# Unread TensorE products between stages, halved score steps and a new step order, in an eight-core transformer kernel

### Which function is being tuned?

```python
x = x + attn(_layernorm(x), ...)                # 16 heads of 8, full attention over 256 tokens
x = x + six_layers(_layernorm(x), ...)          # DEPTH 6, 16 heads of 64, WINDOW 32
x = x + state_space(_layernorm(x), ...)         # short convolution, chunked scan, gated norm
x = x + two_layers(_layernorm(x), ...)          # DEPTH 2, 8 heads of 64, WINDOW 64

def _layernorm(x, axis=-1, eps=1e-05):
    m = jnp.mean(x, axis=axis, keepdims=True)
    v = jnp.var(x, axis=axis, keepdims=True)
    return (x - m) / jnp.sqrt(v + eps)

# one layer of the six
qkv = shift_tokens(x) @ Wqkv                    # 128 -> 3 * 1024
q, k = rotary(l2norm(q) * qs), rotary(l2norm(k) * ksc)
sim = einsum('bhwie,bhwje->bhwij', bq, bk2) * 8.0   # windows of 32, each sees itself and the one before
x = x + (softmax(where(mask, -max, sim)) @ bv2) @ Wo
a, gate = split((layernorm(shift_tokens(x)) * g + bln) @ W1 + b1)
x = x + (a * gelu(gate)) @ W2 + b2
```

### What does the change do?

Three things are changed. First, `scores_32`, the score step of the six-layer stage, is cut into two steps of 8 heads each: the first writes the mask and heads 0 to 7, the second heads 8 to 15, and only the second signals `s_full`. Second, `keep_busy` takes the bank as an argument and is called in waits of TensorE between the stages, in the first block of each layer stage (`u == 0`), in the layer norm of the last block (`m == c.N - 1`), and in the state-space module. Third, the step orders of all four engines in the six-layer stage (`"lb"`) are rewritten; most primes rise by one because the table is also cut at another point of the cycle. The order of the two-layer stage (`"ld"`) stays.

```diff
--- before.py
+++ after.py
@@ -47,19 +47,20 @@
 ORDER = {
     "lb": {
         "pe": """
-            D0.1'' P0.0' D0.2'' P0.1' V0.0' Q0.0 R1.0' Q0.1 R1.1' V0.1' R1.2' R1.3' Q0.2 O0.0' S1.0' Q0.3
-            O0.1' Q0.4 W0.0' P1.0' P1.1' V1.0' Q0.5 V1.1' O1.0' Q1.0 O1.1' R0.0 W1.0' Q1.1 N0.0' R0.1 Q1.2
-            R0.2 R0.3 Q1.3 B0.0' S0.0 F0.0' F0.1' F0.2' D0.0' Q1.4 Q1.5""",
+            R1.2'' R1.3'' Q0.2' O0.0'' S1.0'' O0.1'' S1.1'' Q0.3' W0.0'' P1.0'' Q0.4' V1.0'' P1.1'' Q0.5' V1.1''
+            O1.0'' Q1.0' O1.1'' R0.0' W1.0'' Q1.1' N0.0'' R0.1' Q1.2' R0.2' R0.3' Q1.3' B0.0'' S0.0' F0.0''
+            S0.1' F0.1'' F0.2'' Q1.4' D0.0'' Q1.5' D0.1'' P0.0' D0.2'' P0.1' V0.0' Q0.0 R1.0' R1.1' V0.1' Q0.1""",
         "act": """
-            g0.1'' g0.2'' e0.0' e0.1' v1.0' p0.0' h0.0 p0.1' v1.1' q0.0 r1.0' q0.1 r1.1' r1.2' r1.3' q0.2
-            o0.0' o0.1' q0.3 e1.0' e1.1' p1.0' p1.1' v0.0 v0.1 o1.0' q1.0 o1.1' x0.0' q1.1 r0.0 r0.1 q1.2 r0.2
-            r0.3 q1.3 n0.0' g0.0'""",
+            h0.0' p0.1'' q0.0' v1.1'' r1.0'' r1.1'' q0.1' r1.2'' r1.3'' q0.2' o0.0'' o0.1'' q0.3' e1.0'' p1.0''
+            e1.1'' p1.1'' v0.0' o1.0'' v0.1' q1.0' o1.1'' x0.0'' r0.0' q1.1' r0.1' q1.2' r0.2' r0.3' q1.3'
+            n0.0'' g0.0'' g0.1'' g0.2'' e0.0' e0.1' p0.0' v1.0'""",
         "dve": """
-            y0.0'' h0.0 n0.0' n0.1' r0.0 n0.2' n0.3' r0.1 r0.2 m1.0' m1.1' r0.3 n1.0' n1.1' n1.2' n1.3' r1.0
-            x0.0' l0.0' r1.1 k0.0' r1.2 r1.3 e0.0' m0.0 m0.1 e0.1' e0.2'""",
+            n0.0''' n0.1''' r0.0'' n0.2''' n0.3''' r0.1'' r0.2'' m1.0''' m1.1''' r0.3'' n1.0''' n1.1''' n1.2'''
+            n1.3''' r1.0'' x0.0''' l0.0''' r1.1'' k0.0''' r1.2'' r1.3'' e0.0''' m0.0'' e0.1''' m0.1'' e0.2'''
+            y0.0''' h0.0'""",
         "pool": """
-            m0.1' a0.3' t0.0' m0.2' m0.3' s0.0'' a1.0' a1.1' a1.2' i1.0' a1.3' m1.0' m1.1' m1.2' m1.3' a0.0
-            a0.1 a0.2 i0.0 m0.0""",
+            a1.0''' a1.1''' a1.2''' i1.0''' m1.0''' m1.1''' a1.3''' m1.2''' m1.3''' a0.0'' a0.1'' a0.2'' i0.0''
+            m0.0'' m0.1'' a0.3'' m0.2'' m0.3'' s0.0''' t0.0''""",
     },
     "ld": {
         "pe": """
@@ -1160,25 +1161,37 @@
                 return last
 
 
-            def finish(done):
+            def keep_busy(n, bank):
+
+                for _ in range(n):
+                    mm(bank[:, 0:P], ident[:], ident[:])
+
+
+            def wait_normed(stats, root, normed):
+                keep_busy(4, proj[1])
+                pe.wait_ge(s.ln_stats, stats)
+                keep_busy(6, proj[1])
+                pe.wait_ge(s.rstd_ready, root)
+                keep_busy(4, proj[1])
+                pe.wait_ge(s.e_ready, normed)
+
+
+            def finish(done, root):
+                keep_busy(3, proj[1])
                 pe.wait_ge(s.xT_ready, done)
                 turn_tiles(turn[0], lambda t: xT[:, t * P:(t + 1) * P]).then_inc(s.e_turned, 1)
-                pe.wait_ge(s.e_ready, 2 * done)
+                wait_normed(2 * done, root, 2 * done)
                 turn_tiles(turn[1], lambda t: ln_h[:, t, :]).then_inc(s.e_back, 1)
 
-            def keep_busy(n):
-
-                for _ in range(n):
-                    mm(sc[1][:, 0:P], ident[:], ident[:])
 
             pe.wait_ge(s.id_in, 16)
-            keep_busy(8)
+            keep_busy(8, sc[1])
             pe.wait_ge(s.x_in, 16)
             turn_tiles(turn[0], lambda t: xin[:, t, :]).then_inc(s.e_turned, 1)
-            keep_busy(6)
+            keep_busy(6, sc[1])
             pe.wait_ge(s.e_ready, 1)
             turn_tiles(turn[1], lambda t: ln_h[:, t, :]).then_inc(s.e_back, 1)
-            keep_busy(3)
+            keep_busy(3, sc[1])
             pe.wait_ge(s.e_out, 1)
 
             pe.wait_ge(s.a_in, 64)
@@ -1248,7 +1261,8 @@
             mm(proj[0][:, 0:(T - 1) * P], a_wo[:], oT[:, 0, 0:(T - 1) * P])
             pe.wait_ge(s.a_o, T)
             mm(proj[0][:, (T - 1) * P:T * P], a_wo[:], oT[:, 0, (T - 1) * P:T * P]).then_inc(s.a_acc, 1)
-            finish(1)
+            finish(1, 2)
+            keep_busy(6, ops)
             pe.wait_ge(s.x_ready, 1)
 
             def layers(c):
@@ -1270,6 +1284,8 @@
                         pe.wait_ge(c.h_top, u // TS + 1)
                         pe.wait_ge(c.h_bot, u // TS + 1)
                     job = u * c.J + j
+                    if u == 0 and j >= 2:
+                        keep_busy(4, ops)
                     if job >= 2:
 
                         u2, i = (job - 2) // c.J, (job - 2) % c.J
@@ -1283,6 +1299,8 @@
 
 
                 def turn_qk(u, t, j):
+                    if u == 0 and j == 0:
+                        keep_busy(8, ops)
                     pe.wait_ge(c.roped, u * QK + j + 1)
                     take_turn(j % 2, c.qk_stored, u * QK + j + 1)
                     for i in range(4):
@@ -1311,23 +1329,25 @@
                     last.then_inc(c.s_full, 1)
 
 
-                def scores_32(u, t, _):
-                    if u >= 1:
-                        pe.wait_ge(c.o_ready, c.G * u)
-                    pe.wait_ge(c.qk_stored, (u + 1) * QK)
-                    for n in range(P // QB):
-                        for i in range(2):
-                            r, lo = slice(HD * i, HD * (i + 1)), HD * i + (QB if n or t % 2 else 0)
-                            mm(sc[i][QB * n:QB * (n + 1), :], identb[r, lo:lo + QB], mask[r, 0, :], stop=False)
+                def scores_32(u, t, i):
+                    if i == 0:
+                        if u >= 1:
+                            pe.wait_ge(c.o_ready, c.G * u)
+                        pe.wait_ge(c.qk_stored, (u + 1) * QK)
+                        for n in range(P // QB):
+                            for k in range(2):
+                                r, lo = slice(HD * k, HD * (k + 1)), HD * k + (QB if n or t % 2 else 0)
+                                mm(sc[k][QB * n:QB * (n + 1), :], identb[r, lo:lo + QB], mask[r, 0, :], stop=False)
                     b, cols = tile_of(t)
-                    for h in range(c.H):
+                    for h in range(i * c.H // 2, (i + 1) * c.H // 2):
                         r = slice(HD * (h % 2), HD * (h % 2) + HD)
                         for n in range(P // QB):
                             first = cols.start + QB * (n - 1)
                             last = mm(sc[h % 2][QB * n:QB * (n + 1), (h // 2) * 2 * QB:(h // 2 + 1) * 2 * QB],
                                       qT[r, h // 2, t * P + QB * n:t * P + QB * (n + 1)],
                                       kT[r, h // 2, b, first:first + 2 * QB], start=False)
-                    last.then_inc(c.s_full, 1)
+                    if i == 1:
+                        last.then_inc(c.s_full, 1)
 
 
                 def turn_p_32(u, t, i):
@@ -1403,12 +1423,18 @@
 
 
                 def ln_turn(m, _):
+                    if m == c.N - 1:
+                        keep_busy(4, ops)
                     pe.wait_ge(c.h_top2, m + 1)
                     pe.wait_ge(c.h_bot2, m + 1)
                     turn_tiles(acc, lambda t: fT[:, m % B, 1 + P * t:1 + P * t + P], TS).then_inc(c.ln_turned, 1)
 
 
                 def ln_back(m, _):
+                    if m == c.N - 1:
+                        keep_busy(5, ops)
+                        pe.wait_ge(c.ln_stats, m + 1)
+                        keep_busy(4, ops)
                     pe.wait_ge(c.ln_ready, m + 1)
                     turn_tiles(acc, lambda t: ln_h[:, t, :], TS).then_inc(c.ln_back, 1)
 
@@ -1445,10 +1471,12 @@
 
 
             pe.wait_ge(s.m_in, 96)
+            keep_busy(5, proj[1])
             pe.wait_ge(s.m_x, 1)
             turn_tiles(turn[0], lambda t: xT[:, t * P:(t + 1) * P]).then_inc(s.e_turned, 1)
-            pe.wait_ge(s.e_ready, 3)
+            wait_normed(3, 3, 3)
             turn_tiles(turn[1], lambda t: ln_h[:, t, :]).then_inc(s.e_back, 1)
+            keep_busy(3, proj[1])
             pe.wait_ge(s.e_out, 2)
             for t in range(T):
                 last = mm(acc[:, t * M_HEADS:(t + 1) * M_HEADS], xnT[:, t * P:(t + 1) * P], m_win[:, M_DT:M_DT + M_HEADS])
@@ -1535,6 +1563,13 @@
                     initial(b)
             pe.wait_ge(s.m_L_st, B * M_HEADS)
 
+            keep_busy(6, proj[1])
+            pe.wait_ge(s.m_g, T)
+            keep_busy(4, proj[1])
+            pe.wait_ge(s.m_ssr, T)
+            keep_busy(5, proj[1])
+            pe.wait_ge(s.rstd_ready, 4)
+            keep_busy(3, proj[1])
             pe.wait_ge(s.m_yn, T)
             for j in range(2):
                 for t in range(T):
@@ -1544,10 +1579,12 @@
                 pe.wait_ge(s.m_yT_st, j + 1)
                 last = mm(acc[:], m_wout[:, j, :], m_yT[:, j, :], start=(j == 0), stop=(j == 1))
             last.then_inc(s.m_acc, 1)
-            finish(2)
+            finish(2, 5)
+            keep_busy(6, ops)
 
             layers(ld)
 
+            keep_busy(5, proj[1])
             pe.wait_ge(s.m_x, 2)
             turn_tiles(turn[0], lambda t: xT[:, t * P:(t + 1) * P]).then_inc(s.fin_t, 1)
```

### Where does the old version spend its time?

One profiled execution on the slowest core, in us unless ns is written; L12 is line 12 of the kernel. 1 busy time (PEld: TensorE's weight loads), 2 busy tenths in 40 slices (PEclk: granted clock), 3 DMA queues, 4 the chain that ended last, 5 costly groups with the idle time before them and its releaser, 6 DMA issues.

```text
span 755.5 us, 24447 instructions; the slowest of 8 cores (745.2 to 755.5 us)
## 1 busy us (share of the span) xinstructions
PE 641.2 (85%) x10028; PEld 443.0 (59%) x10036; DVE 505.1 (67%) x1067; ACT 405.4 (54%) x727; POOL 416.0 (55%) x767
## 2 busy tenths in 40 slices
PE   6995789989999898999899989989668647898884
PEld 5773256666666566666666656657437414565663
DVE  4675477878787767787778776874345454766742
ACT  3672255747566556566666556656245123566552
POOL 3001586767777776777766866674045036556520
PEclk9898589999999999999999999999879677999996
DMA  7300511131323221422232221111040020000000
GB/s 147 97 2 13 169 40 45 42 76 41 112 55 105 79 73 46 114 71 82 69 91 67 86 77 46 46 37 45 2 111 1 0 92 2 1 1 1 2 1 14
DMA packets 35214, 41.53 MB, mean 55 GB/s; under 512 B 6520, under 2 KB 19872, under 8 KB 35104
## 3 DMA queue, kind: packets, MB, share of 16 engines
q1 hardware_dynamic: 34672, 39.91, 20.0%
q10 hardware_dynamic: 432, 0.07, 0.1%
HBM read 22.13 MB, written 0.26 MB: 30 GB/s over the span
## 4 chain that ended last, share of the span: by engine, by line
PE 64%; DVE 18%; ACT 7%; issue 6%; POOL 5%; DMA 0%; DVEq 0%; POOLq 0%; ACTq 0%
PE proj L1155 17%; PE sc L1155 11%; PE acc L1155 10%; PE turn L1155 6%; PE ops L1155 5%; PE turn L1289 4%; PE turn L1388 3%; PE turn L1337 2%; DVE ssq L956 2%; DVE rcs L962 2%; PE turn L1216 2%; DVE rcs L963 2%; DVE a_nmax L900 2%; PE acc L1159 2%; ACT pbuf L638 1%
## 5 line engine op out<-in xcount | busy, mean ns | idle before, releaser
L1155 PE MATMUL proj<-wqkv,hT 128*128 128x512 f32 x336 | 187.8, 652 | 15.2 <-DVE rcs L963 8.9
L584 POOL TENSOR_TENSOR rcs<-rcs 128x512 f32<-128x512 f32 x112 | 141.7, 1271 | 80.6 <-DVE rcs L963 79.3
L597 POOL TENSOR_TENSOR rcs<-rcs,inv 128x512 f32<-128x512 f32 x112 | 114.9, 1049 | 1.6
L956 DVE TENSOR_REDUCE ssq<-region 128x8 f32<-128x512 f32 x112 | 75.8, 677 | 51.6 <-ACT region L696 29.7
L696 ACT ACTIVATE region<-proj 128x512 f32<-128x512 f32 x112 | 66.9, 598 | 52.6 <-PE proj L1155 52.3
L1155 PEld LDWEIGHTS proj<-wqkv,hT 128*128 128x128 f32 x336 | 56.3, 202 | 41.4 <-DVE rcs L963 19.1
L962 DVE TENSOR_TENSOR rcs<-proj,rots 128x512 f32<-128x512 f32 x112 | 76.3, 681 | 0.0
L963 DVE TENSOR_TENSOR rcs<-proj,rots 128x512 f32<-128x512 f32 x112 | 76.3, 681 | 0.0
L1289 PE MATMUL turn<-ident,rcs 128*128 128x128 f32 x448 | 65.9, 283 | 8.5 <-POOL rcs L597 8.5
L1289 PEld LDWEIGHTS turn<-ident,rcs 128*128 128x128 f32 x448 | 53.6, 145 | 33.0 <-issue 16.1
L638 ACT ACTIVATE oT<-turn 128x512 f32<-128x512 f32 x68 | 40.5, 595 | 57.0 <-PE turn L1388 54.2
(11 more groups left out here) (203 smaller groups left out, 1313.7 us busy)
## 6 DMA issues: line engine op xcount, KB each, us to landing
v_win<-v_tile SPq DMA_DIRECT2D x96, 130.0 KB, 2.4
wqkv<-in_L0f_wqkv SPq DMA_DIRECT2D x36, 256.0 KB, 3.8
v_win<-v_tile SPq DMA_DIRECT2D x72, 65.0 KB, 2.1
wo<-in_L0f_wo SPq DMA_DIRECT2D x24, 128.0 KB, 3.7
w<-in_L0f_w SPq DMA_DIRECT2D x6, 341.0 KB
wqkv<-in_L1f_wqkv SPq DMA_DIRECT2D x6, 256.0 KB, 4.8
rows<-in_lb_rows SPq DMA_DIRECT2D x6, 128.0 KB, 4.2
w<-in_L0f_w SPq DMA_DIRECT2D x6, 128.0 KB
```

The source lines that it names most:

```text
L584: pool.tensor_tensor(rc[k % 4], rc[k % 4], rs[k % 4], ALU.add).then_inc(c.summed, 1)
L597: pool.tensor_tensor(v, v, f, ALU.mult).then_inc(c.roped, 1)
L956: dve.tensor_reduce(ssq[:, u % 2, 8 * j:8 * j + 8], sq[k % 2].rearrange("p (h d) -> p h d", d=HD), AX_X, ALU.add).then_inc(c.sum_ready, 1)
L1155: return pe.matmul(o, l, r, start=start, stop=stop, skip_group_check=True)
```

### What were the times without the change?

| | before |
|---|---|
| time, median of 3 runs | 755.42 us (755.29 to 756.36) |
| profiled execution, its own time | 757.31 us |
| span of the slowest core in it | 755.5 us (core 4) |
| spans of the 8 cores | 745.2 to 755.5 us |
| TensorE matmul busy in the span | 641.2 us (85%) |
| VectorE, ScalarE, GpSimd busy | 505.1, 405.4, 416.0 us |
| mean granted TensorE clock, core 4 | 0.932 |

### What was predicted before the run?

It took nearly always occupied TensorE to bound the six-layer stage, and a thin engine-to-engine chain at low clock the work between stages. Sum: 755.4 - 11 + 2 - 2 = 744.4 us; predicted 744, range 733 to 755.

### What happened to the run time?

New time over old: 0.9867, so faster.

| | before | changed |
|---|---|---|
| time, median | 755.89 us (755.29 to 759.1, 4 runs) | 746.33 us (745.21 to 748.0, 4 runs) |
| ratio, 95% interval | | 0.9867 (0.983 to 0.9904) |
| spans of the 8 cores in the profile | 745.2 to 755.5 us | 738.2 to 743.3 us |
| time at half clock in a span, median core | 94.8 us | 27.7 us |

The last row is summed from the clock records of each core in the two traces. The time fell by 9.6 us. Some executions ran with the cores of one die at a lower clock for long; the ratios and the times of the experiments leave these out, and differences in the experiments are taken by the ratio.

The account below looks back on a forecast made before the run.

Parts of the forecast that it names:

- The products give 11 us back and cost 2: Between the stages: unread products hold the clock in most waits, about 11 us back, less about 2 us of cost.
- a ceiling of 22.6 us: Three low-clock stretches between stages: the most to win if busy time shrinks with the clock, 22.6 us.
- The last block's feed-forward products: Six-layer stage's end: 5.12 us of chain would be about half; the same again estimated at the two-layer stage's end.
- The first stretch: 72 to 96 us, clock 0.58: VectorE and GpSimd set much of the pace, so only some 3 of 7 us return.
- Groups of products that outlast their wait, or run at the low clock, cost 2 us: In the waits given unread products: a group outlasting its wait or running at the low clock costs about 2 us.
- Order and halves win 2 us of the waits on issue: Six-layer stage: splitting long runs of small products lets other work stand between, 2 us net out of 30.5.
- The way to the other side: Twelve blocks: each split score step delays its softmax 1.2 us, +14 us against 9 back, 760 us; slower 0.07.

### Why was the prediction right in its time and wrong in its terms?

The time was forecast as 744 us (733 to 755), faster; the measured 746.33 us is 9.6 us below before.

**The main cause** of the shorter time is TensorE's clock between the stages and at their edges. A median core spent 94.8 us of its span at half clock before (the lower level, 1.2 GHz, against 2.4) and 27.7 us after. With only the unread products added the kernel was 5.5 us faster (ratio 0.9927, 0.9903 to 0.9952); the changed kernel is 7.3 us faster than the one with only the new order and halves (0.9867 against 0.9964 of before). The clock fell in the kernel before while TensorE waited through a layer norm: over 68 to 72 us it was busy 0.35 us, and the next 16 us ran at 0.50 (each line: window, length, busy time of TensorE, its weight loads, VectorE, ScalarE and GpSimd, then the clock):

```profile
68.00:72.00 4.00, 0.35 (x4) 0.12 (x1) 2.32 (x12) 0.00 (x0) 2.13 (x3) 0.97 0.00 0
72.00:76.00 4.00, 1.13 (x5) 0.76 (x5) 2.31 (x6) 0.41 (x1) 0.30 (x1) 0.50 0.37 64
84.00:88.00 4.00, 3.18 (x4) 1.00 (x4) 3.13 (x6) 1.09 (x2) 2.25 (x5) 0.50 0.18 55
```

With the products the clock is 1.00 over 72 to 96 us, where it had been 0.58. The Trainium skill, "TensorE: Matmul & The Clock Gate", in "What's actually happening", says that "the default state is throttled, and activity releases the throttle"; by that rule products whose results nobody reads hold the clock as well as real ones, and the trace agrees.

**"The products give 11 us back and cost 2": mechanism right, net too large.** Of a ceiling of 22.6 us 11 us were booked, less 2 us of cost, 9 us net. Measured were 5.5 us alone and 7.3 us on top of the new order. The gain where the products stand was nearly as booked: with the products alone the two norms, the two first blocks, the state-space module and the last stretch took 9.4 us less on the mean core. The step that missed is the rest: the six-layer stage from its first scores on and the two-layer body took 2.8 us more (the first module 0.4 us less), so the mean core won 7.0 us, and the slowest core, which sets the time, 5.5 us. One term of the gain was also smaller than booked. The last block's feed-forward products were 5.12 us of the chain and were to be halved. From the end of the layer norm's transposes to the end of the last product it was 7.7 us before (540.83 to 548.55) and 6.1 us after (535.90 to 541.99): 1.6 us won, not 2.5, since a table load of 1.24 us and the activations of ScalarE became the chain. The two ends in the chain before:

```profile
540.14 0.69 PE acc L1159 x2
...
547.84 0.71 PE acc L1155 x2
```

The first stretch was sized rightly: 3 us forecast, 0.5 + 2.6 = 3.1 us measured.

**"Groups of products that outlast their wait, or run at the low clock, cost 2 us": wrong cause.** The stretch from the first module's output to the first projection, into which 23 calls were put, got shorter, 9.2 to 8.7 us. What the products did cost came elsewhere: with products alone the last stretch of the six-layer stage took 33.4 us instead of 31.6, although its clock was better, and there a score step, a run of very small products, now stood for 1.5 to 2.1 us waiting for instructions, on all eight cores, where it had not before.

**"Order and halves win 2 us of the waits on issue": about the right size alone, and mis-read.** Alone they gave 2.7 us (ratio 0.9964, 0.9942 to 0.9986), and on top of the products 4.5 us (0.9867 against 0.9927). But the total wait of weight loads on issue at the scores did not fall: 14.5 us before, 18.7 us after. The sum says little; the few long stops matter (over 0.9 us, inside a score step), of which a core had 5.5 before, 2 with order and halves alone, and 4 (3.5 in the profile of a second run) in the changed kernel. By means over the cores they took 8.3 us before and 2.6 us with order and halves alone, and the six-layer stage became 3.1 us shorter from its first scores on: fewer stops are enough to account for this gain. What stands between the halves decides much of it: with the two halves put side by side in the new order, so that nothing stands between them, the kernel lost 9.1 us (0.9978 against 0.9858 of before), nearly the whole gain, with 6 long stops per core. So the split, with other work in it, was no minor term of a good order; it is what makes this order with these products a gain.

**The way to the other side**, a softmax delayed by 1.2 us in each of twelve blocks because it starts only after the second half, didn't show: the body of the six-layer stage went from 415.2 to 412.5 us.

So the total was close because two errors met: the products' net gain was put too high by 1.7 to 3.5 us, and that of order and halves too low by 0.7 to 2.5 us. That they nearly cancel is luck.

**What stays open.** Why the new order with its halves together is slower than the old order with its steps whole (six-layer stage 452.4 against 448.1 us from the first scores on, both with the products) was not separated further; the long stops took about as long in both (10.2 and 10.1 us on the mean core) and the half clock 10.2 against 6.4 us. Nor was a kernel tried that only moves the long stops and changes nothing else. That they cost this much rests on the kernel with its halves side by side against the one with them apart: from the first scores to the stage's end the mean core took 450.9 against 443.9 us, 7.0 us more; its long stops took 10.2 against 4.2 us, and its half clock lasted 10.2 against 2.6 us.

### What carries over to other kernels?

Where a chain of other engines leaves TensorE idle and its clock low in the slices of the page, products nobody reads are cheap in waits that are already there; put them in every wait of the chain, also in the first and last block of a stage (worth 4.8 us here), and expect back only what TensorE still holds of the chain once it runs at full clock. After each such insertion look again for long waits on issue in runs of very small products, for they move. Break such runs with steps of larger work, and compare an order by its few longest stops, not by the sum of waits on issue.

### What did the runs show of the hardware that was not expected?

The long stops are tied to the count of instructions. Numbering every TensorE instruction that the trace records, the sequencer's too, from the first one on: in all eight profiles and on all cores, each long stop in a score step came right before an instruction whose number leaves 187 when divided by 256. In the kernel before they are numbers such as 4027, 8123, 8891 and 15035; with the products, which add 610 recorded instructions in all, 5563, 12475, 16571 and 17851. Across kernels it is the same places in the count and other places in the work, which is how products added at one stage make a stop in another. A whole score step holds 136 matmul instructions (8 for the mask, 128 of 64 columns) and as many weight loads, 272 together; in the changed kernel with its halves put side by side, 117 of the matmuls went by in about 1.6 us, and then TensorE stood for 2.02 us.

The trace also shows the instructions arriving. The page of the changed kernel has a DMA queue named for them:

```profile
q8 instruction: 83, 1.36, 0.8%
```

These are 83 packets of 16,384 bytes on each core, one for each block of 256 of its 21,243 recorded instructions (80 in the kernel before, with 20,633). Most took about 1.05 us, the longest 2.2 us. Matched in order, no block of 256 began sooner than 1.16 us after its packet had landed, and all 281 long stops of the eight profiles ended 1.17 to 1.58 us after that landing. In the stop of 2.02 us just named, on that profile's core 0, the packet was on its way from 482.43 to 483.77 us, TensorE ran dry at 483.3 us and went on at 485.3 us. So a long stop is TensorE waiting for its next 256 instructions, because a run of very small ones used up the last 256 sooner than the next packet came. What sets the moment at which a packet is sent is not shown.

The Trainium skill, "Advanced Engine Details and Errata", in "ISA Cache", has the line "Cache line size: 16KB → 256 instructions"; the trace agrees, in the size of the packets and in the spacing of the stops. Put between the halves, four transposes of 0.66 us went with a stop of 1.21 us instead of 2.02.
